# Start-up reordered and attention turned into one list of steps, in a ternary-weight macaron block on 8 cores

### Which function is being tuned?

```python
def _quantize(W):
    gamma = jnp.mean(jnp.abs(W))
    return jnp.clip(jnp.round(W / (gamma + 1e-5)), -1.0, 1.0)

def ffn(x, W1, b1, W2, b2):              # W1 (4096,1024), W2 (1024,4096)
    h = relu(einsum('bsd,fd->bsf', x, _quantize(W1)) + b1)
    return einsum('bsf,df->bsd', h, _quantize(W2)) + b2

def attn(x, w_q, w_k, w_v):              # one head of width 1024, causal
    q, k, v = x @ w_q, x @ w_k, x @ w_v
    a = softmax(causal(q @ k.T / sqrt(1024)))
    return a @ v

x = x + 0.5 * ffn(layernorm(x), W1, b1, W2, b2)     # x (16, 2048, 1024) f32
x = x + attn(layernorm(x), w_q, w_k, w_v)
x = x + 0.5 * ffn(layernorm(x), W1, b1, W2, b2)
```

### Which lines change?

The start-up is put in another order. W1 is loaded first, the tokens after its eighth slot. Wq, Wk and Wv are loaded late, by GpSimd with a cast to bf16 in the transfer (Wv from HBM to HBM), once half of W2 is quantised. A is formed after FA0's second product, beside the layer norm that follows it, and is written directly to where the queries read it. Quantising is one VectorE pass (times 1/gamma, plus 1.5 x 2^23, which rounds) and one ScalarE Sign; relu of FA0 goes to VectorE, 4 of the 16 sums of |W2| too. Attention is one list of steps that all engines follow: Q queries, S scores, V values, T transposes of probabilities, O outputs, A, B, C the next unit's layer norm. The last attention carries the last layer norm (before, that ran after it), and the last FB computes its first four blocks for tokens 0 to 383, then 384 to 511. Each tile has its own probabilities (two buffers for the transposed), outputs alternate between two rings of banks, and they wait per group of 8 transposes.

```diff
-AHEAD = (4, 2, 1, 1)
+QUERIES = "Q0 A0 Q1 A1 Q2 B0 Q3 C0 A2 Q4 B1 Q5 C1 A3 Q6 B2 Q7 C2 "
+STEPS = (
+    QUERIES + "V0 B3 S0 S1 S2 S3 V1 C3 V2 V3 V4 V5 T0 V6 T1 V7 O0 T2 O1 T3 O2 O3",
+    QUERIES + "V0 B3 S0 S1 V1 C3 V2 S2 V3 S3 V4 V5 V6 T0 V7 T1 O0 T2 O1 T3 O2 O3",
+    QUERIES + "V0 B3 S0 V1 C3 S1 V2 V3 S2 V4 V5 S3 V6 T0 V7 T1 O0 T2 O1 T3 O2 O3",
+    QUERIES + "V0 B3 S0 V1 C3 V2 S1 V3 V4 S2 V5 V6 S3 T0 V7 T1 O0 T2 O1 T3 O2 O3",
+)
+LAST = ("Q0 Q1 Q2 Q3 Q4 Q5 Q6 Q7 V0 S0 V1 V2 S1 V3 V4 S2 V5 V6 S3 T0 V7 T1 "
+        "O0 A0 T2 O1 B0 A1 T3 C0 O2 B1 A2 C1 O3 A3 B2 C2 B3 C3")
+SLOT = [13, 14, 15, 12] + list(range(12))
+W2Q_SLOT = [16, 13, 14, 15]
+MAGIC = 1.5 * 2 ** 23
+DVE_SUMS = (3, 7, 11, 15)
...
         def start():
...
-            for i in range(UT):
-                load_x(0, i)
-            for m in range(12):
-                s = 13 + m % 4
-                if m >= 4:
-                    e.wait_ge(v_cast, m - 3)
-                src = (wqT, wkT, wv)[m // 4][(m % 4) * 256:(m % 4 + 1) * 256, :]
-                e.dma_start(out=slot(s)..., in_=src...).then_inc(dF[s], 16)
             for j in range(16):
+                if j == 8:
+                    for i in range(UT):
+                        load_x(0, i)
...
             for k in range(16):
+                e.wait_ge(s_q, k + 1)
+                load_w2(k, SLOT[k])
                 if k % 2 == 1:
                     fs = k // 2
                     e.dma_start(out=w1q[fs], in_=w1s[:, fs % 3]).then_inc(dS1[fs % 3], 16)
...
     def tensor_prog(e):
...
             transposed()
-            queries(0)
-            queries(1)
-            for b in range(4):
-                e.wait_ge(freeA[b], A.used(b))
-            for i in range(ahead):
-                scores(i)
...
+            for kind, n in steps(c):
+                if kind == "Q":
+                    queries(n)
+                elif kind == "S":
+                    scores(n)
...
         e.wait_ge(dC, 64)
-        product_a()
         for _ in range(UT):
             transposes()
         gamma(0)
...
                 if kind == "FA" and c == 0:
-                    for _ in range(UT):
-                        transposes()
+                    product_a()          # transposes inside it, after its blocks 6, 8, 10, 12
...
     def vector_prog(e):
...
-            e.tensor_scalar(low, src, nthr[:, mat:mat + 1], None, ALU.is_lt).then_inc(v_qh, 1)
-            e.wait_ge(v_qh, n + 1)
-            e.scalar_tensor_tensor(dst, src, thr[:, mat:mat + 1], low, ALU.is_gt, ALU.subtract, saturate=False
-                                   ).then_inc(v_q, 1)
+        def rounded(mat, j):
+            e.tensor_scalar(slot(SLOT[j]), slot(SLOT[j]), inv[:, mat:mat + 1], MAGIC,
+                            ALU.mult, ALU.add).then_inc(v_rnd, 1)
+        def sum_abs(k):
+            e.wait_ge(dF[SLOT[k]], 32)
+            e.reduce_sum(gp[:, 1, k:k + 1], slot(SLOT[k]), axis=AX, apply_absolute_value=True
+                         ).then_inc(v_abs, 1)
...
     def scalar_prog(e):
...
+        def quantize(mat, j):
+            e.wait_ge(v_rnd, 16 * mat + j + 1)
+            if mat == 0:
...
+                if fs >= 3:
+                    e.wait_ge(fullA[3], fs - 2)
+                    e.wait_ge(dS1[fs % 3], 16 * (fs // 3))
...
+            e.activation(dst, src, ACTF.Sign, bias=mag_ap, saturate=False).then_inc(s_q, 1)
...
             if kind == "FA" and c == 0:
+                for j in range(16 + 3):
+                    if j < 16:
+                        quantize(0, j)
+                    if j >= 3 and j - 3 not in DVE_SUMS:
+                        sum_abs(1, j - 3)
+                A.skip(FC)
+                return
...
+        def product_a():
+            for n in range(16):
+                kb, hf = n % DC, n // DC
+                b, u = A.take()
+                e.wait_ge(fullA[b], u)
+                e.activation(AV_(hf, kb, 0, 512), pA[b][:], ACTF.Copy, scale=1.0 / 32.0
+                             ).then_inc(freeA[b], 1)
+                if n in (3, 4, 6, 8):
+                    inv_std("LN2", 0, (3, 4, 6, 8).index(n))
...
     def gpsimd_prog(e):
...
         add_b2("LN1", 0)
+        e.wait_ge(s_q, 16 + 8)
+        e.dma_start(out=WQT, in_=wqT.rearrange("(c p) d -> p c d", p=128)).then_inc(dG, 16)
+        e.dma_start(out=WKT, in_=wkT.rearrange("(c p) d -> p c d", p=128)).then_inc(dG, 16)
+        for dh in range(2):
+            e.dma_start(out=wv_d[dh], in_=wv.rearrange("(c p) d -> p c d", p=128)[:, :, dh * 512:(dh + 1) * 512]
+                        ).then_inc(dGV, 16)
```

More of the change, by code:

```diff
@@ L191, in build_program @@
     dS1 = [SEM(f"dS1{i}") for i in range(3)]
-    dSA = [SEM(f"dSA{i}") for i in range(12)]
-    dSV = [SEM(f"dSV{i}") for i in range(2)]
+    dSA = [SEM(f"dSA{i}") for i in range(2)]
+    dG = SEM("dG")
+    dGV = SEM("dGV")
     dAV = [SEM(f"dAV{i}") for i in range(2)]
-    v_cast = SEM("v_cast")
     s_abs = SEM("s_abs")
+    v_abs = SEM("v_abs")
     v_thr = SEM("v_thr")
-    v_qh = SEM("v_qh")
-    v_q = SEM("v_q")
+    v_rnd = SEM("v_rnd")
+    s_q = SEM("s_q")
     v_bn = SEM("v_bn")
@@ L240, in build_program, with steps, next_norm @@
     LN = ln_index()
+    def steps(c):
+        text = STEPS[place(c)] if c + 1 < NU else LAST
+        return [(w[0], int(w[1])) for w in text.split()]
+    def next_norm(c):
+        return ("LN1", c + 1) if c + 1 < NU else ("LN3", c)
     N_FFN1 = 2 * NU
@@ L291, in start @@
                     e.dma_start(out=w1q[fs], in_=w1s[:, fs % 3]).then_inc(dS1[fs % 3], 16)
-            e.wait_ge(s_abs, 32)
+            e.wait_ge(s_abs, 32 - len(DVE_SUMS))
             e.dma_start(out=b2h[:], in_=b2r).then_inc(dB2, 16)
[L295 to L306, removed]
+            e.wait_ge(s_q, 32)
             for i in range(UT):
                 load_x(1, i)
+        def store_a():
+            for hf in range(2):
+                A.skip(DC)
+                for b in range(4):
+                    e.wait_ge(freeA[b], A.used(b))
+                e.dma_start(out=a_d[hf].rearrange("p c d -> p (c d)"),
+                            in_=big_bf[:, AV0 + hf * 4096:AV0 + (hf + 1) * 4096]).then_inc(dSA[hf], 16)
@@ L326, in attention @@
         def attention(c):
[L327 to L343, removed]
+            for kind, n in steps(c):
+                if kind == "Q":
+                    b, u = A.take()
+                    if n % 4 == 3:
+                        if c == 0:
+                            e.wait_ge(dGV, 32)
+                            e.wait_ge(dSA[n // 4], 16)
+                        e.wait_ge(fullA[b], u)
+                        load_av(wv_d, n // 4)
+                elif kind == "V":
+                    b, u = Y.take()
+                    if n % 4 == 3 and c + 1 < NU:
+                        e.wait_ge(fullY[b], u)
+                        load_av(a_d, n // 4)
+                elif kind == "S":
+                    A.skip(place(c) + 1)
+                elif kind == "O":
+                    (Y, A)[n % 2].skip(2)
         def ffn2(kind, c):
@@ L366, in sync_prog @@
         start()
-        A.skip(16)
         Y.skip(2)
@@ L374, in sync_prog @@
                 ffn2(kind, c)
+                if kind == "FA" and c == 0:
+                    store_a()
         for i in range(8):
@@ L410, in product_a @@
         def product_a():
[L412 to L420, removed]
+            e.wait_ge(dG, 32)
+            state["a"] = []
+            for n in range(16):
+                kb, hf = n % DC, n // DC
+                b, u = open_bank(A, freeA)
+                for dc in range(DC):
+                    m = e.matmul(pA[b][:], WQT[:, dc, kb * 128:(kb + 1) * 128],
+                                 WKT[:, dc, hf * 512:(hf + 1) * 512],
+                                 start=(dc == 0), stop=(dc == DC - 1))
+                m.then_inc(fullA[b], 1)
+                state["a"].append((b, u))
+                if n in (6, 8, 10, 12):
+                    transposes()
         def ffn1(kind, c):
@@ L424, in ffn1 @@
             hooks = (kind == "FA" and c > 0) or (kind == "FB" and c + 1 < NU)
-            transposed()
-            for fc in range(FC):
+            last = kind == "FB" and c == NU - 1
+            if last:
+                late, late_u = (R.k - 1) % 2, R.used((R.k - 1) % 2)
+                e.wait_ge(freeT[1 - late], R.used(1 - late))
+                n = state["w1"]
+                e.wait_ge(dW1[n % 3], 16 * len([m for m in range(FS, n + 1) if m % 3 == n % 3]))
+                for lo, hi in ((0, 384), (384, 512)):
+                    if lo > 0:
+                        e.wait_ge(freeT[late], late_u)
+                    for fc in range(4):
+                        b = fc
+                        if lo == 0:
+                            open_bank(A, freeA)
+                        for ci in range(DC):
+                            m = e.matmul(pA[b][:, lo:hi], w1s[:, n % 3, ci, fc * 128:(fc + 1) * 128],
```

(189 more changed lines are left out.)

217 lines of the change are left out of this document (44 added, 173 removed).

### Where does the old version spend its time?

How to read it: one execution, slowest core, us unless ns; L and a number is a source line. 1 busy time by engine, 2 the same in 40 slices (tenths; PEclk the granted TensorE clock), 3 DMA queues, 4 the chain that set the end, 5 groups by cost and what they waited for, 6 DMA issues and landing times.

```text
span 2568.6 us, 30174 instructions; the slowest of 8 cores (2558.9 to 2568.6 us)
## 1 busy us (share of the span) xinstructions
PE 2354.8 (92%) x11604; PEld 1095.8 (43%) x11604; DVE 869.0 (34%) x1298; ACT 378.7 (15%) x753; POOL 159.8 (6%) x70
## 2 busy tenths in 40 slices
PE   1467789999999999999999989999999999999889
PEld 0122344444444444444444444444444444444444
DVE  2377752314413253214423143223413153121321
ACT  0453021101101021011111011011101021010110
POOL 0002011001100011001000011001100011000010
PEclk9688889999999999999999999999999999999989
DMA  9975321113101211013011131013101121011010
GB/s 281 248 235 160 108 80 52 33 58 107 58 9 66 98 42 58 25 66 107 17 50 34 58 107 66 17 58 107 54 29 58 66 74 66 9 66 58 1 42 33
DMA packets 62667, 190.32 MB, mean 74 GB/s; under 512 B 5184, under 2 KB 25792, under 8 KB 58432
## 3 DMA queue, kind: packets, MB, share of 16 engines
q1 hardware_dynamic: 58048, 184.19, 22.1%
q10 hardware_dynamic: 4480, 4.20, 0.8%
HBM read 163.20 MB, written 25.17 MB: 73 GB/s over the span
## 4 chain that ended last, share of the span: by engine, by line
PE 86%; DVE 6%; SPq 3%; DMA 2%; issue 2%; ACT 0%; DVEq 0%; ACTq 0%
PE pA L437 33%; PE pY L478 16%; PE pA L478 16%; PE pY L541 5%; PE pA L506 5%; PE pA L496 4%; PE pY L516 4%; SPq L276 3%; PE pT L395 2%; DVE big L700 2%; DVE xm L698 1%; DVE w1s L700 1%; DMA big<-wqT 1%; DMA big<-w2t 1%; PE pT L529 1%
## 5 line engine op out<-in xcount | busy, mean ns | idle before, releaser
L437 PE MATMUL pA<-xa,w1s 128*128 128x512 bf16 x2048 | 452.5, 381 | 12.5 <-ACT hb L901 6.4
L437 PE MATMUL pA<-big,w1s 128*128 128x512 bf16 x2048 | 449.4, 380 | 1.2 <-DVE big L635 1.2
L478 PE MATMUL pA<-big,hb 128*128 128x512 fp8e4 x1920 | 419.3, 379 | 0.0
L478 PE MATMUL pY<-big,hb 128*128 128x512 fp8e4 x1920 | 419.3, 379 | 0.0
L719 DVE TENSOR_SCALAR hb<-pA,b_sb 128x512 bf16<-128x512 f32 x240 | 180.1, 751 | 515.6 <-PE pA L437 515.6
L901 ACT ACTIVATE hb<-pA,b_sb 128x512 bf16<-128x512 f32 x272 | 185.3, 686 | 1147.6 <-PE pA L437 1147.6
L437 PEld LDWEIGHTS pA<-xa,w1s 128*128 128x128 fp8e4 x2048 | 199.3, 98 | 252.5 <-issue 22.3
L437 PEld LDWEIGHTS pA<-big,w1s 128*128 128x128 fp8e4 x2048 | 199.5, 98 | 237.4 <-issue 3.5
L478 PEld LDWEIGHTS pY<-big,hb 128*128 128x128 bf16 x1920 | 187.9, 98 | 226.5
L478 PEld LDWEIGHTS pA<-big,hb 128*128 128x128 bf16 x1920 | 187.9, 98 | 226.5
L541 PE MATMUL pY<-big,hb 128*128 128x512 bf16 x544 | 132.7, 401 | 27.0 <-DVE hb L784 27.0
(11 more groups left out here) (59 smaller groups left out, 1201.4 us busy)
## 6 DMA issues: line engine op xcount, KB each, us to landing
w1s<-w1q SPq DMA_DIRECT2D x120, 512.0 KB, 3.2
big<-w2t SPq DMA_DIRECT2D x19, 1024.0 KB, 11.7
big<-w1t SPq DMA_DIRECT2D x16, 1024.0 KB, 16.7
big<-a_d SPq DMA_DIRECT2D x16, 1024.0 KB, 4.9
big<-wv_d SPq DMA_DIRECT2D x16, 1024.0 KB, 5.5
x<-x SPq DMA_DIRECT2D x16, 512.0 KB, 4.4
big<-x SPq DMA_DIRECT2D x16, 512.0 KB, 4.6
out<-x SPq DMA_DIRECT2D x16, 512.0 KB, 2.9
```

What stands on the lines that cost most here:

```text
L437: m = e.matmul(pA[b][:], w1s[:, n % 3, ci, (fc % 4) * 128:(fc % 4 + 1) * 128], xin(ci), start=(ci == 0), stop=(ci == DC - 1))
L478: m = e.matmul(ps[b][:], h_(fc, i * 128, (i + 1) * 128), W2_(fc, dh * 512, (dh + 1) * 512), start=(fc == 0), stop=(fc == FC - 1))
```

### How long did it take before?

| | |
|---|---|
| time, median of 3 runs | 2566.01 us (2565.08 to 2598.16) |
| profiled execution: its own time, span of its slowest core | 2570.16 us, 2568.6 us |
| busy in the span: PE, DVE, ACT, POOL | 92%, 34%, 15%, 6% |
| PE busy, granted clock, DMA rate from 0 to 100 us | 33.97 us, 0.88, 262 GB/s |
| the same from 100 to 200 us | 50.67 us, 0.75, 251 GB/s |
| the same from 200 to 300 us | 72.95 us, 0.90, 150 GB/s |
| the same from 300 to 400 us | 81.61 us, 0.84, 62 GB/s |
| the same from 400 to 500 us | 100.00 us, 1.00, 34 GB/s |
| PE busy from 2400 to 2570 us | 146.95 of 170 us |
| PE's waits over the span, outputs for the copies of transposed probabilities | 27.0 us, 16 times, longest 2.1 us |
| PE's waits over the span, scores for the copies of queries | 8.4 us, 8 times |

### What happened to the run time?

Faster: a run takes 3.9% less time than it did.

The changed kernel takes 2474.61 us, the kernel before 2568.36 us in the same measurement: a ratio of 0.9608 (95% interval 0.9519 to 0.9697), 3.9% faster. The ratio is that of the means, 2474.07 and 2574.99 us, and the second holds one run of 2598.16 us; by the medians the change brought 94.5 us, 3.7%.

A forecast was written before the change was run, and what follows sets the result against it. Start-up was taken as bound by transfers ahead of W1, with further gaps inside the attentions. Start-up 56 us (63 + 8 - 15), first attention 8, other attentions 15 and last norm 12 sum to 91 us: 2475 us, range 2440 to 2510.

The forecast's parts named there:

- W1 about 63 us sooner: Start-up: with W1 first only 18 MB precede it, at 262 GB/s about 75 us instead of 137.8, some 63 us less.
- W2 in 75 us after W1: FA0's first stage: transfer rate hardly changes, ScalarE needs only 56 us, so W2 is in at about 150 us.
- 8 us from quantising on two engines: FA0's second product: W2's 66 us of quantising, split over two engines, hides behind 55 us of TensorE; about 8 us less.
- 15 us lost to forming A late: After FA0: A costs TensorE 28 to 32 us but fills the 21 us layer norm; with load waits, 15 us lost.
- The route to "not faster": Start-up: GpSimd's 8 MB casting loads need some 130 us instead of 40, TensorE stands; about 2566 us; within 2% 0.08.
- 8 us of gaps in the first attention: First attention, which lasts 53 us: the change closes about 8 us of gaps.
- 15 us of copies in the others: Other attentions lose 27.0 us to copies of probabilities and 8.4 us of queries; the step list saves about 15 us.
- The last layer norm, 18.5 us alone on the chain, mostly hidden: 12 us: End of the kernel: merging the last layer norm into the last attention mostly hides its 18.5 us, saving 12 us.

### Why was the prediction right, and where it was not?

The main cause of the measured 3.9% is the order of the transfers at the start: W1, whose whole absolute sum must be known before FA0 can begin, no longer queues behind 12 MB of Wq, Wk and Wv and 4 MB of stores. FA0's first product begins at 85.5 us instead of 146.7. Putting 12 MB of unused loads ahead of W1 cost 38.4 us; with 4 MB of stores as well it cost 55.6 us of the 94.5 us that the change had brought, and nothing else was undone in those runs. A kernel in which VectorE's casts and evictions had been the limit would have lost almost nothing by them. Of the 61.2 us at the start 5.7 did not come back and were not separated. The second cause is the order of steps in the attentions, 20.9 us between the traces.

- **W1 about 63 us sooner.** Right in size: 61.2 us at FA0's start. The reckoning took 18 MB at a profile's mean of 262 GB/s and got 75 us; the transfers ended at about 77 us and the sums at 80.4. It named only the loads of Wq, Wk and Wv as what W1 no longer waits for. At its rate these 12 MB are 48 us (an estimate), and the rest of its 63 came in by subtraction. The runs give 38.4 us for the loads, which moved at over 300 GB/s, and 17.2 us for the stores of A and Wv, 4.2 MB in the same window, which it did not name.
- **W2 in 75 us after W1, because the transfers' rate stays and ScalarE needs only 56 us.** Right in the number: FA0's first stage went from 77.8 to 74.1 us. In that stage the chain of waits passes three times through 12 to 13 us in which ScalarE waits for a slot of W2, with the DMA engines busy all the time from 100 to 150 us, at 328 to 335 GB/s. But each load starts only when a Sign has freed its slot, so the chain goes back and forth between loads and ScalarE; which of the two sets the 74 us was not tried.
- **8 us from quantising on two engines.** Nearly right: FA0's second product fell from 68.7 us to 57.8, close to the 55 us of TensorE's own work. With W2 on VectorE alone the kernel took 2481.4 us, 7.6 us more. The reason is not only the number of passes: beside GpSimd's adds four of VectorE's passes took 7.6 us longer in that run, and so they did in the kernel before.
- **15 us lost to forming A late.** Right: from the end of FA0's second product to the queries it is 35.6 us instead of 21.9, a loss of 13.7 us, of which 4.6 us are a wait for the late load of Wk. The route to "not faster", casting loads that take 130 us, did not come: Wq and Wk landed within 43 us of the first issue (179.1 to 221.7 us), near the 40 us that the prediction took without a row behind them.
- **8 us of gaps in the first attention and 15 us of copies in the others.** Low: 9.2 and 20.1 us in the six that followed. In the first, only part is closed gaps: 5.5 us are the same matmuls at a granted clock of 1.00 instead of 0.86, and 3.1 of these 5.5 stayed with the old order of steps. In the kernel before, TensorE had little to do in the layer norm ahead of that attention and in its first 10 us (14.0 us busy from 300 to 325 us, clock 0.64); in the changed kernel forming A fills that time (25.0 us busy from 225 to 250 us, clock 0.98). So part of what forming A costs there seems to come back behind it; that was read from these windows and not tried alone. With the old order of steps in these seven attentions, and all else as changed, the kernel took 2496.1 us, 22.3 us more, and the outputs' waits for copied transposes rose from 1.3 to 15.2 us in the six (19.3 in the kernel before).
- **The last layer norm, 18.5 us alone on the chain, mostly hidden: 12 us.** This step failed. The last attention with its norm became 3.8 us shorter in the traces, and with the norm put back behind the attention, and the last feed-forward's first blocks not split, the kernel took 2475.0 us against 2473.84, no difference that can be measured; the 3.8 us therefore come from something else in that attention. The prediction counted on other work to cover the norm, with no row behind its 12 us, and did not ask in which order TensorE takes the two: the list makes it transpose the first normalised tile before the third output, and VectorE normalises that tile only after the second output's result has come. TensorE waits 12.3 us for the norm's tiles and copies there, against 15.2 us with the norm alone. But its granted clock from 2320 to 2340 us is 0.75 and 0.84, where it stays at 1.00 with the norm behind, and the third and fourth output take 16.6 us instead of 13.1. The hole was cut into pieces rather than filled, and the little that was filled went into slower matmuls.

The start gained 62.0 us net instead of 56, the first seven attentions 29.3 instead of 23, the last attention 3.8 instead of 12, and the rest 1.2: 96.3 us between the profiled spans, 94.5 between the medians, against the 91 summed. That the sum came so close is in part luck, since two terms too low made up for the norm.

### What carries over to other kernels?

When a statistic of a whole matrix gates the first product, order the transfers by who gates whom, and count the stores in that window as well as the loads: here each moved megabyte was worth 3 to 4 us of the end. Take the rate for such a sum from the loads in question, since two sets of loads in one kernel differed by about a quarter. Merging a tail into the work before it gained nothing here, because TensorE had to take the tail's pieces in order between its own and was granted a clock of 0.75 and 0.84 around the holes: look at which instruction an engine would wait for at each place of the list.

### What did the runs show of the hardware that was not expected?

- VectorE slows while GpSimd adds two tensors in SBUF. In the run with W2 on VectorE alone, the same two passes took 1.30 and 2.36 us, and 3.19 and 4.25 us in the stretch in which GpSimd added the bias (161 to 176 us). The kernel before shows the same four durations from 229 to 244 us, with ScalarE idle and the DMA engines at 1 GB/s, so neither of those is the cause. The changed kernel's rounding pass took 2.19 us on the mean of the ten from 156 to 176 us, against 1.30 us undisturbed. The Trainium skill, page "GPSIMD Engine Reference", section Specifications, says that GpSimd shares its SBUF interfaces with VectorE and contends with VectorE instructions in a two-port mode or with two SBUF inputs; the trace agrees for the two-input pass, which takes 1.8 times as long, and shows a factor of 2.5 for the one-input pass, whose mode it does not show.
- GpSimd's casting loads of 4 MB each went one after the other, the second issued 18.7 us after the first, when that had landed (179.06 + 18.3 us); why the second waited, no run shows:

```profile
179.06 1.12 POOL L1022 DMA_DIRECT2D big<-wqT  x1 [7.66 <-ACT big L905]
197.72 0.90 POOL L1023 DMA_DIRECT2D big<-wkT  x1 [17.54 <-issue]
```
